# A second 2x2 level inside products 5, 2 and 1 of the first three layers

## What was changed

For g from 4 to 47, pairs are taken two at a time: q stands for g0 = 2q and g1 = 2q + 1, q from 2 to 23. Products 5, 2 and 1 of the two pairs together are one product of 256 rows, 8 k-tiles and 512 tokens; each is split in 2x2 again and computed with seven inner products of 128 rows, 4 k-tiles and 256 tokens, 28 matmuls of 256 columns where there were 16 of 512. Four inner sums of weights are formed on VectorE for each product and double pair, four inner differences of activations once in the opening. Inner products 1 and 5 go to a scratch bank (6 or 7), are copied to the home bank and to a small buffer by ScalarE, and products 6 and 7 are added to what stands in the scratch bank; two VectorE additions and another ScalarE copy carry the scratch bank over to the home banks. Products 3, 4, 6 and 7 stay as they were; they are interleaved with the inner steps in a new order on TensorE, VectorE and ScalarE. The load of the fourth layer's block 12 moves to the end of the third layer. Declarations of semaphores are left out below.

```diff
+Q0, Q1 = 2, G16 // 2 - 1
+INNER = (5, 2, 1)
+A_OF = {1: ("A", 0), 2: ("A", 1), 3: ("S", 3), 4: ("A", 3), 5: ("S", 0), 6: ("S", 1), 7: ("S", 2)}
+B_OF = {1: ("B", 0, 0), 2: ("B", 1, 0), 3: ("B", 1, 1), 4: ("T", 3), 5: ("T", 0), 6: ("T", 1), 7: ("T", 2)}
+HOME = {5: (0, 3), 2: (1, 4), 1: (2, 5)}
+SCRATCH = {5: 6, 1: 6, 2: 7}
...
+            if m in (5, 2, 1) and g < G16:
+                c0 = 24576 + INNER.index(m) * 4096 + (g % 2) * 1024
+            elif m in (5, 2, 1):
+                c0 = 24576 + (g % 2) * 6144 + INNER.index(m) * 2048
...
+        def w_inner(m, j):
+            kind, i = A_OF[j]
+            c0 = 24576 + INNER.index(m) * 4096 + (0 if kind == "A" else 2048) + i * 512
+            return sW[:, c0:c0 + 512]
+        def w_quarter(m, i):
+            c0 = 24576 + INNER.index(m) * 4096 + i * 512
+            return sW[:, c0:c0 + 512]
+        def x_inner_sum(m, i):
+            slot, lo = {5: (6, 0), 2: (6, 4096), 1: (3, 4096)}[m]
+            return f_at(slot, F16, lo + i * 1024, 1024).rearrange("p (k t) -> p k t", k=4)
+        def x_quarter(m, kh, th):
+            return FORM0[m].rearrange("p (k t) -> p k t", k=8)[:, 4 * kh:4 * kh + 4, th * 256:(th + 1) * 256]
+        def x_inner(m, j, k):
+            if B_OF[j][0] == "B":
+                return x_quarter(m, B_OF[j][1], B_OF[j][2])[:, k, :]
+            return x_inner_sum(m, B_OF[j][1])[:, k, :]
+        def p5_buf(m):
+            return {5: sP5[:, 0:256], 2: sP5[:, 256:512], 1: sST[:, 0:256]}[m]
...
                 if g == G16 - 1:
-                    e.wait_ge(s_m[1], done(g))
+                    e.wait_ge(s_id[5], nth(Q1))
+                    e.wait_ge(s_id[2], nth(Q1))
+                    load_blk(3, "12")
+                    e.wait_ge(s_id[1], nth(Q1))
                     load_blk(3, "21")
...
+            def inner(q, m, j, bank, lo, start=False):
+                w = w_inner(m, j)
+                for k in range(4):
+                    mm = e.matmul(ps[bank][:, lo:lo + 256], w[:, k * 128:(k + 1) * 128], x_inner(m, j, k),
+                                  start=(start and k == 0), stop=(k == 3), skip_group_check=True)
+                return mm
+            def inner_a(q, m):
+                e.wait_ge(s_ws[m], 4 * nth(q))
+                if q == Q0:
+                    e.wait_ge(s_xt[m], 4)
+                inner(q, m, 1, SCRATCH[m], 0, start=True)
+                inner(q, m, 5, SCRATCH[m], 256).then_inc(s_ia[m], 1)
+            def inner_b(q, m):
+                e.wait_ge(s_i11[m], 2 * nth(q))
+                inner(q, m, 2, HOME[m][0], 0)
+                inner(q, m, 6, SCRATCH[m], 0).then_inc(s_ib[m], 1)
+            def inner_c(q, m):
+                e.wait_ge(s_i12[m], nth(q))
+                inner(q, m, 7, SCRATCH[m], 0)
+                inner(q, m, 3, HOME[m][0], 256).then_inc(s_ic[m], 1)
+            def inner_d(q, m):
+                e.wait_ge(s_i21[m], nth(q))
+                inner(q, m, 4, HOME[m][1], 0).then_inc(s_id[m], 1)
...
+            for q in range(1, Q1 + 1):
+                g0, g1 = 2 * q, 2 * q + 1
+                if q >= Q0:
+                    inner_a(q, 1)
+                product_3(g0)
+                if q >= Q0:
+                    inner_d(q, 2)
+                    inner_b(q, 1)
+                product_4(g0)
+                if q >= Q0:
+                    inner_c(q, 1)
+                product_3(g1)
+                if q >= Q0:
+                    inner_d(q, 1)
+                product_6(g0)
+                if q < Q1:
+                    inner_a(q + 1, 5)
+                    product_7(g0)
+                    inner_b(q + 1, 5)
+                    inner_a(q + 1, 2)
+                    product_6(g1)
+                    inner_c(q + 1, 5)
+                    inner_b(q + 1, 2)
+                    product_4(g1)
+                    inner_d(q + 1, 5)
+                    inner_c(q + 1, 2)
+                    product_7(g1)
+                else:
+                    product_4(g1)
+                    product_7(g0)
...
+            def w_inner_sums(q, m):
+                s1, s2, s3, s4 = (w_inner(m, j) for j in (5, 6, 7, 3))
+                a11, a12, a21, a22 = (w_quarter(m, i) for i in range(4))
+                e.wait_ge(s_w[m], done(2 * q + 1))
+                if q > Q0:
+                    e.wait_ge(s_id[m], nth(q) - 1)
+                e.tensor_tensor(s1, a21, a22, ALU.add).then_inc(s_ws[m], 1)
+                e.tensor_tensor(s3, a11, a21, ALU.subtract).then_inc(s_ws[m], 1)
+                e.wait_ge(s_ws[m], 4 * nth(q) - 3)
+                e.tensor_tensor(s2, s1, a11, ALU.subtract).then_inc(s_ws[m], 1)
+                e.wait_ge(s_ws[m], 4 * nth(q) - 1)
+                e.tensor_tensor(s4, a12, s2, ALU.subtract).then_inc(s_ws[m], 1)
+            def x_inner_sums(m):
+                t1, t2, t3, t4 = (x_inner_sum(m, i) for i in range(4))
+                b11, b12, b21, b22 = (x_quarter(m, i // 2, i % 2) for i in range(4))
+                e.tensor_tensor(t1, b12, b11, ALU.subtract).then_inc(s_xt[m], 1)
+                e.tensor_tensor(t3, b22, b12, ALU.subtract).then_inc(s_xt[m], 1)
+                e.wait_ge(s_xt[m], 1)
+                e.tensor_tensor(t2, b22, t1, ALU.subtract).then_inc(s_xt[m], 1)
+                e.wait_ge(s_xt[m], 3)
+                e.tensor_tensor(t4, b21, t2, ALU.subtract).then_inc(s_xt[m], 1)
+            def inner_12(q, m):
+                e.wait_ge(s_ib[m], nth(q))
+                e.wait_ge(s_i11[m], 2 * nth(q))
+                e.wait_ge({5: s_c22, 2: s_c11, 1: s_e}[m], done(2 * q - 2))
+                e.tensor_tensor(ps[HOME[m][0]][:, 256:512], ps[SCRATCH[m]][:, 0:256], p5_buf(m),
+                                ALU.add).then_inc(s_i12[m], 1)
+            def inner_22(q, m):
+                e.wait_ge(s_ic[m], nth(q))
+                e.wait_ge({5: s_c22, 2: s_c11, 1: s_e}[m], done(2 * q - 1))
+                e.tensor_tensor(ps[HOME[m][1]][:, 256:512], ps[SCRATCH[m]][:, 0:256], p5_buf(m),
+                                ALU.add).then_inc(s_i22[m], 1)
+            def whole(g, m):
+                if g < 4 or g >= G16:
+                    e.wait_ge(s_m[m], plain(g))
+                else:
+                    e.wait_ge((s_ic, s_id)[g % 2][m], nth(g // 2))
...
+            w_sum(3, 5)
+            w_sum(3, 2)
+            make_d(2)
+            w_sum(3, 1)
+            make_e(2)
+            w_sum(2, 6)
+            w_sum(2, 7)
+            e.wait_ge(s_std, STD_NO[(1, "22")])
+            e.wait_ge(s_f[3], 4)
+            pieces(0, 6, 2)
+            make_d(3)
+            make_e(3)
+            e.wait_ge(s_f[4], 2)
+            pieces(0, 7, 2)
+            e.wait_ge(s_norma, 4)
+            x_inner_sums(5)
+            w_sum(4, 5)
+            w_sum(5, 5)
+            w_inner_sums(2, 5)
+            close6(2)
+            w_sum(3, 6)
+            w_sum(4, 2)
+            w_sum(5, 2)
+            x_inner_sums(2)
+            close7(2)
+            w_inner_sums(2, 2)
+            inner_12(2, 5)
+            w_sum(3, 7)
+            w_sum(4, 1)
+            w_sum(5, 1)
+            close6(3)
+            inner_22(2, 5)
+            inner_12(2, 2)
+            e.wait_ge(s_f[1], 4)
+            x_inner_sums(1)
+            w_inner_sums(2, 1)
+            for q in range(Q0, Q1 + 1):
+                g0, g1 = 2 * q, 2 * q + 1
+                make_d(g0)
+                close7(g0 - 1)
+                inner_22(q, 2)
+                if q < Q1:
+                    w_sum(g0 + 2, 5)
+                    w_sum(g1 + 2, 5)
+                    w_inner_sums(q + 1, 5)
+                inner_12(q, 1)
+                make_d(g1)
+                w_sum(g0, 6)
+                w_sum(g0, 7)
+                inner_22(q, 1)
+                make_e(g0)
+                if q < Q1:
+                    w_sum(g0 + 2, 2)
+                    w_sum(g1 + 2, 2)
+                else:
+                    w_sum(G16, 5)
+                make_e(g1)
+                w_sum(g1, 6)
+                close6(g0)
+                if q < Q1:
+                    w_inner_sums(q + 1, 2)
+                else:
+                    w_sum(G16, 2)
+                w_sum(g1, 7)
+                close7(g0)
+                if q < Q1:
+                    inner_12(q + 1, 5)
+                    w_sum(g0 + 2, 1)
+                    w_sum(g1 + 2, 1)
+                    close6(g1)
+                    inner_22(q + 1, 5)
+                    inner_12(q + 1, 2)
+                    w_inner_sums(q + 1, 1)
+                else:
+                    w_sum(G16, 1)
+                    blocks(3, "11", "22")
+                    pieces(3, 1, 4)
...
+            def inner_11(q, m):
+                e.wait_ge(s_ia[m], nth(q))
+                e.wait_ge({5: s_c22, 2: s_c11, 1: s_e}[m], done(2 * q - 2))
+                e.activation(ps[HOME[m][0]][:, 0:256], ps[SCRATCH[m]][:, 0:256], AF.Copy, bias=0.0,
+                             scale=1.0).then_inc(s_i11[m], 1)
+                if q > Q0:
```

(187 more changed lines are left out.)

## The program it belongs to

```python
xn = layernorm(x)                                  # x: 8192 x 2048
# branch 1: W_in 8192 x 2048, conv_w 4096 x 4096, W_out 2048 x 4096
xa, z = split(xn @ W_in.T)                         # two 4096 wide halves
ya = (xa @ conv_w.T) * D * silu(z)
a  = ya @ W_out.T
# branch 2: W1 4096 x 2048, W2 4096 x 4096, W3 2048 x 4096
h = relu(xn @ W1.T + b1)
h = relu(h @ W2.T + b2)
b = h @ W3.T + b3
out = x + a + b
```

## The kernel as it stood

| what | value |
|---|---|
| time, median of 3 runs | 1791.46 us (1791.01 to 1793.78) |
| the profiled execution, its own time | 1788.14 us |
| span of the profiled execution (slowest core, core 3) | 1786.6 us; the eight cores 1784.1 to 1786.6 |
| TensorE (PE), matmuls | busy 1761.6 us, 99% of the span, 10000 recorded |
| VectorE (DVE) | busy 868.0 us, 49% |
| ScalarE (ACT) | busy 240.2 us, 13% |
| GpSimd (POOL) | busy 151.1 us, 8% |
| chain of work that ended last | PE 98%, DVE 1%, DMA 1% |
| granted TensorE clock, mean of the eight cores | 0.998 to 1.000 of full speed |

### Profiler output for the unedited kernel

The page is one execution under the profiler, slowest core; times in us unless marked ns, Lnnn a source line. Parts: engine busy times, 40 slices in busy tenths (PEclk is TensorE's granted clock), DMA queues, the critical chain, the costliest instruction groups (busy, mean ns, idle before and its releaser), DMA issues.

```text
span 1786.6 us, 26404 instructions; the slowest of 8 cores (1784.1 to 1786.6 us)
## 1 busy us (share of the span) xinstructions
PE 1761.6 (99%) x10000; PEld 975.3 (55%) x10000; DVE 868.0 (49%) x1097; ACT 240.2 (13%) x373; POOL 151.1 (8%) x176
## 2 busy tenths in 40 slices
PE   5999999999999999999999999999999999999999
PEld 3444444444444444444444444444444888888888
DVE  6644444444444674444444753333333743266443
ACT  4211122222222200000000011111111100000000
POOL 0000000000010000000000000000000111122221
PEclk9999999999999999999999999999999999999999
DMA  8645555555457534333444822333335866997663
GB/s 284 176 129 147 162 162 142 157 165 142 130 159 252 179 118 142 126 112 119 138 142 163 285 93 97 106 118 118 118 113 185 245 140 135 203 254 139 119 112 59
DMA packets 64666, 271.80 MB, mean 152 GB/s; under 512 B 6560, under 2 KB 24480, under 8 KB 49056
## 3 DMA queue, kind: packets, MB, share of 16 engines
q1 hardware_dynamic: 31552, 169.88, 32.3%
q0 software_dynamic: 32448, 91.76, 19.3%
q10 hardware_dynamic: 544, 8.47, 1.6%
HBM read 211.37 MB, written 67.11 MB: 156 GB/s over the span
## 4 chain that ended last, share of the span: by engine, by line
PE 98%; DVE 1%; DMA 1%; issue 0%; ACT 0%; SPq 0%; DVEq 0%; ACTq 0%
PE ps L527 74%; PE ps L625 22%; PE ps L502 2%; DMA sF<-X 1%; DVE sST L645 0%; PE ps L486 0%; ACT sF L1015 0%; DVE sF L664 0%; DVE sM L657 0%; DVE sM L929 0%; DVE sST L647 0%; SPq L277 0%; DVE sST L651 0%; DVEq L646 0%; DVEq L650 0%
## 5 line engine op out<-in xcount | busy, mean ns | idle before, releaser
L527 PE MATMUL ps<-sF,sW 128*128 128x512 bf16 (+1 forms) x6160 | 1330.4, 379 | 0.4 <-issue 0.2
L527 PEld LDWEIGHTS ps<-sF,sW 128*128 128x128 f16 x6160 | 602.5, 98 | 727.8 <-issue 2.2
L689 DVE TENSOR_TENSOR sW<-sW 128x1024 f16<-128x1024 f16 (+1 forms) x390 | 340.9, 902 | 157.5 <-DMA sW<-W 122.8
L625 PE MATMUL ps<-sW,sF 128*128 128x256 f16 x3584 | 391.6, 273 | 0.0
L625 PEld LDWEIGHTS ps<-sW,sF 128*128 128x128 bf16 x3584 | 350.6, 98 | 41.0
L694 DVE TENSOR_TENSOR sM<-ps,sM 128x512 f32<-128x512 f32 x78 | 53.9, 691 | 336.0 <-ACT sM L1034 335.9
L1034 ACT ACTIVATE sM<-ps 128x512 f32<-128x512 f32 x78 | 46.6, 597 | 605.3 <-PE ps L527 605.3
L678 DVE TENSOR_TENSOR sF<-sF 128x2048 bf16<-128x2048 bf16 (+1 forms) x86 | 99.3, 1216 | 3.1 <-DMA sF<-H2S 1.3
L462 POOL DMA_DIRECT2D OUT<-sM x62 | 74.1, 1233 | 294.0 <-DVE sM L902 122.8
L734 DVE TENSOR_TENSOR sM<-ps,sM 128x512 f32<-128x512 f32 (+1 forms) x78 | 53.9, 691 | 89.8 <-PE ps L527 89.7
L875 DVE TENSOR_TENSOR sW<-sW 128x2048 f16<-128x2048 f16 x80 | 93.2, 1216 | 3.5 <-DMA sW<-WO 3.5
(11 more groups left out here) (41 smaller groups left out, 298.9 us busy)
## 6 DMA issues: line engine op xcount, KB each, us to landing
sW<-W SPq DMA_DIRECT2D x48, 1024.0 KB, 10.5
sW<-WC SPq DMA_DIRECT2D x32, 1024.0 KB, 7.2
sW<-WX SPq DMA_DIRECT2D x32, 512.0 KB, 7.3
sW<-WZ SPq DMA_DIRECT2D x32, 512.0 KB, 6.9
sW<-W SPq DMA_DIRECT2D x32, 512.0 KB, 7.3
sW<-WO SPq DMA_DIRECT2D x16, 1024.0 KB, 8.3
OUT<-sM POOLq DMA_DIRECT2D x62, 256.0 KB, 5.6
ZS<-sM POOLq DMA_DIRECT2D x16, 512.0 KB, 7.1
```

The source lines that it names most:

```text
L527: mm = e.matmul(ps[bank][:], w[:, k * 128:(k + 1) * 128], x[:, k * TH:(k + 1) * TH], start=(m in (5, 2, 1) and k == 0), stop=(k == nk - 1) ...
L625: mm = e.matmul(ps[OB[m][u]][:, lo:lo + CW], f[:, k * TH + tp * 128:k * TH + (tp + 1) * 128], w[:, k * CW:(k + 1) * CW], start=(m in (5, 2 ...
L689: e.tensor_tensor(w_at(g, m), raw(g, a), raw(g, b), op).then_inc(s_w[m], 1)
```

## A guess before measuring

The prediction took TensorE to bound the kernel where the change acts: 1791.5 us, less 25 us of matmul time, plus 5.5 us of waiting in the opening, gives 1772 us, between 1764 and 1784, with a 0.86 chance of faster by over 0.2%.

## On the chip

New time over old: 0.9889, so faster.

The time went from 1791.24 to 1772.13 us (medians of four runs): ratio 0.9889, 95% interval 0.987 to 0.9908. Executions in which one die ran at a lower clock (here one of the change's four, 1922.12 us, with cores 0 to 3 at 0.91 to 0.93; the other three have a median of 1771.82 us) are left out of the ratios and of the times of the experiments. A later chip lowered TensorE's clock inside the double pairs, so times are compared within one chip, and what a double pair costs is read at a granted clock of 1.00.

A forecast was written before the change was run, and what follows sets the result against it.

The forecast's parts named there:

- The saving on TensorE: In each of 22 double pairs, 48 wide matmuls become 84 narrow ones: 1.14 us saved each, 25 us over the kernel.
- The added work fits on VectorE: In each double pair, some 7.5 us added to 11.4 us: 19 of 23 us, each operation finishing 0.4 us or more early.
- The case that was given for the other side: Inner chain between engines: one crossing 2 us late per double pair adds 44 us, ending near 1816 us; chance of slower 0.10.
- The opening: Before the first inner products, TensorE waits about 1.6 us for product 5 and 4 us for product 2: 5.5 us, once.
- The sum: Whole kernel: 1791.5 us less 25 us saved plus 5.5 us of waits in the opening gives 1772 us.

## Looking back

### Why the prediction was right

The forecast was 1772 us, the measured median 1772.13 us. The main cause of the gain is what the forecast named: TensorE was busy without a gap in the first three layers (behind the opening), and computing seven inner products in place of eight takes 12 narrow matmuls, of 256 columns, out of each of 22 double pairs (two pairs of row blocks whose products 5, 2 and 1 are computed together). With one inner product of each seven computed twice, that is, with those 12 matmuls put back and every wait, copy and addition of the change kept, the kernel took 1800.97 us for 1771.88 us beside it on the same chip, and the double pair 24.29 us for 22.98 us. The whole gain is the matmuls left out; the new order by itself loses some 9 us against the kernel before (1792.23 us there). The traces account for about that much: 7.5 us in the opening and 22 x (24.29 - 24.18) = 2.4 us, as two matmuls of 256 columns cost a little more than one of 512 (218.2 ns for 215.9).

- **The saving on TensorE.** The forecast took 110 ns for a matmul of 256 columns from the output stage, where it could be no more than that, and got 1.14 us for each double pair and 25 us in all. Measured were 109.1 ns and 24.18 - 22.98 = 1.20 us, 26.4 us in all. The step was right and 1.4 us short. The Trainium skill, "TensorE: Matmul & The Clock Gate", section "Back-to-back issue gap", lists 262 cycles for 256 columns and 518 for 512 when the clock is full, as the gap of an isolated matmul; at 2.4 GHz that is an estimate of 109.2 and 215.8 ns. The trace agrees, for a stream of them, with 109.1 and 215.9 ns.
- **The added work fits on VectorE.** Forecast were 19 us of a double pair of 23; measured are 79% of 22.98, 18 us. With the inner weight sums cut to a thirty-second, VectorE's work in a double pair fell to 15.46 us, and the double pair kept its length, 22.99 us. No wait of TensorE is on record from 102 us to the end of the third layer, and the 12 matmuls put back lengthened the double pair by just their own 1.31 us, so there was no hidden room either. So in the steady state the added work, and the chain from TensorE to ScalarE to VectorE and back, cost nothing. The case that was given for the other side, a crossing that comes 2 us late in each double pair, didn't come.
- **The opening.** Forecast were two waits, 1.6 and 4 us, because the twelve differences of activations and the first inner weight sums stand behind each other on VectorE; measured are 1.95 and 3.51 us and a third of 0.29 us. (The differences took 7.8 us, for 7.7 us forecast; twelve times the 0.6 us given for one would be 7.2.) Left out was that the clock fell after the longer wait: from 90.3 to 94.2 us the granted clock was 0.65, which cost 1.3 us more. From the first product of pair 2 to the first inner product of product 1 the kernel needs 14 x 8 x 215.9 ns + 52 x 109.1 ns = 29.85 us of matmuls and took 37.38 us, so the opening gave back 7.5 us rather than 5.5: counted from when the next matmul was due, the three waits are 2.1, 3.7 and 0.45 us, and the clock is the rest. The clock's part varies: in a repetition of the same kernel, with the same wait, four cores kept a clock of 1.00 and gave back 6.2 us. With the twelve differences moved into the 9.41 us in which VectorE had been idle, this stretch took 31.72 us, the clock stayed at 1.00, and the kernel took 1765.97 us for 1771.88 us.
- **The sum.** 26.4 us gained, 7.5 us given back in the opening and 0.4 us in a wait at the start of the fourth layer make 18.5 us; the two profiles differ by 18.4 us between the first product of pair 2 and the second snapshot of the fourth layer (605.05 and 586.69 us), and the times by 19.1 us. Behind that point both take 1120 us more. The two errors of the forecast, 1.4 us too little gained and 2 us too little given back, nearly cancelled; that the forecast is right to 0.2 us is luck, for its terms were not that exact. The spans of the two profiled executions differ by 15.7 us only: the later one began its products at 63.84 us for 61.32 us, having waited longer for the layer norm of its first rows (20.2 us for 18.1 us). That wait differs from core to core, 16.9 to 20.2 us in the one execution and 17.2 to 18.6 us in the other, so it isn't counted as part of the change.

### What to carry to other kernels

Where one engine is busy without a gap, count what the change takes from that engine at the price of a stretch that already runs the new shape, and then look for the place where the added work on the other engines cannot hide: here the steady state swallowed 7 us of VectorE work in each double pair, and a single start swallowed 7.5 us of the gain. Work that depends only on inputs belongs in the idle time that stands before the first dependent step, as the twelve differences did (5.9 us). A wait on TensorE can be dearer than its length: behind the wait of 3.5 us the matmuls ran at a lower clock, for 1.3 us more, on some cores and not on others, while behind those of 1.95 and 1.71 us the clock stayed at 1.00.

### What the runs showed of the hardware that was not expected

On one chip the edited kernels lost the gain to the clock. With the twelve differences moved, the kernel took 1765.97 us on one chip, where the kernel before took 1792.23 us, and 1821.54 us on another, where the kernel before took 1798.1 us. On the second chip the granted clock was 0.81 over 14 us of a double pair in which TensorE had been busy without a gap, at a wide matmul every 262 ns (2.10 us for eight) instead of 215.9; such double pairs took 25.6 us for 22.98 us. Mean clocks were 0.963 to 0.982 there, against 0.99 for the kernel before on most cores, and the loss lay in the first three layers: from 700 to 1390 us, in the fourth and fifth, the clock was 1.00 on that chip too. The Trainium skill, "TensorE: Matmul & The Clock Gate", Part 1, describes a peak-current limiter that takes a die to 13/16 of the clock once three of its cores run dense matmuls, and says to budget for it in all-core kernels. The level agrees with 0.81; that it holds for every all-core kernel doesn't, since eight cores ran at 0.997 to 0.999 with TensorE 98% busy on the other chip. What in the first three layers brings it about there stays open: with the inner weight sums cut to a thirty-second it came too (mean clocks of 0.977 to 0.982). The unedited change wasn't run on that chip, so that it loses its gain there is likely and not shown.

The clock fell after the wait in the opening to 0.65 from 90.3 to 94.2 us, after 3.7 us in which TensorE was busy for 0.25 us. The Trainium skill, "TensorE: Matmul & The Clock Gate", Part 1, says that the slow clock is the default and that activity releases it. The trace agrees, but an equal wait did not always bring it: of the eight cores of a repetition four kept 1.00 behind it, and with the product put back the clock on core 5 was 0.50, the lower level of 1.2 GHz, from 90.3 to 94.2 us, and the 16 matmuls behind the wait took 5.08 us for 2.60.
